# Pooling 2x2 blocks by two additions instead of one reduction, with the sums taken on the way

## The diff under test

The pooled chunk was one reduction over 2x2 blocks followed by a scaling and centring. It becomes the addition of two rows (with twice the shift added, but for chunk 0), then, in three parts, one for each channel of a partition, the addition of neighbouring columns, which also writes the part's sum. Pooled values stay four times as large, and the factor goes into later scales. The sums of the parts replace GpSimd's running sums and the 384-element reductions for the shift and for the channel sums. Chunk 0 is centred after its shift is known, as before, with three new small factors. In the opening's table some squares of ScalarE go to later slots and the second norm product of VectorE goes from slot 4 to slot 2; the steady table keeps its slots (its chunks are only numbered anew).

```diff
-    first = Plan(slots=19, pools={0: 0, 2: 1, 6: 2, 7: 3, 9: 4, 10: 5, 11: 6, 13: 7}, shift=3,
-                  squares={2: 0, 5: 1, 7: 2, 8: 3, 9: 4, 10: 5, 13: 6, 15: 7},
-                  stats=8, group=0, split_gram=0, t={1: 0, 2: 1, 5: 2}, norms={1: 0, 4: 1, 5: 2},
+    first = Plan(slots=19, pools={0: 8, 2: 9, 6: 10, 7: 11, 9: 12, 10: 13, 11: 14, 13: 15}, shift=3,
+                  squares={2: 8, 6: 9, 7: 10, 8: 11, 10: 12, 11: 13, 14: 14, 15: 15},
+                  stats={}, group=0, split_gram=0, t={1: 0, 2: 1, 5: 2}, norms={1: 0, 2: 1, 5: 2},
...
-            def channel_sums_of(s, j):
-
-                pool.wait_ge(centred, NCH * s.b + j + 1)
-                if j == 0:
-                    wait_count(pool, channel_summed, s.b)
-                    nc.gpsimd.tensor_copy(pooled_sum[:, :], pooled[:, j % 2, :]).then_inc(chunk_summed, 1)
-                else:
-                    pool.wait_ge(chunk_summed, NCH * s.b + j)
-                    nc.gpsimd.tensor_tensor(pooled_sum[:, :], pooled_sum[:, :], pooled[:, j % 2, :], ALU.add)\
-                        .then_inc(chunk_summed, 1)
...
-                quads = xs[:, slot(s, j), :].rearrange("p (r a c w) -> p r c a w", a=POOL, w=POOL, c=W // POOL)
-                nc.vector.tensor_reduce(dst, quads, AX.XY, ALU.add).then_inc(pool_taken, 1)
+                wait_count(dve, centred, NCH * s.b + j)
+                wait_count(dve, channel_summed, s.b)
+                rows = xs[:, slot(s, j), :].rearrange("p (r a w) -> p r a w", a=POOL, w=W)
+                half = halves[:, :].rearrange("p (r w) -> p r w", w=W)
+                if j == 0:
+                    nc.vector.tensor_tensor(half, rows[:, :, 0, :], rows[:, :, 1, :], ALU.add).then_inc(pool_taken, 1)
+                else:
+                    nc.vector.scalar_tensor_tensor(out=half, in0=rows[:, :, 0, :], scalar=pair_shift,
+                                                   in1=rows[:, :, 1, :], op0=ALU.add, op1=ALU.add).then_inc(pool_taken, 1)
                 dve.wait_ge(pool_taken, NCH * s.b + j + 1)
+                couples = halves[:, :].rearrange("p (t n w) -> p t n w", t=NT, w=POOL)
+                for t in range(NT):
+                    last = nc.vector.scalar_tensor_tensor(
+                        out=dst[:, t * PCH:(t + 1) * PCH], in0=couples[:, t, :, 0], scalar=1.0, in1=couples[:, t, :, 1],
+                        op0=ALU.mult, op1=ALU.add, accum_out=chunk_sums[:, NT * j + t:NT * j + t + 1])
+                last.then_inc(quads_taken if j == 0 else centred, 1)
                 if j == 0:
-                    nc.vector.tensor_reduce(chunk_sum, dst, AX.X, ALU.add).then_inc(chunk_sum_ready, 1)
-                else:
-                    centre(s, j)
+                    dve.wait_ge(quads_taken, s.b + 1)
+                    nc.vector.tensor_reduce(chunk_sum, chunk_sums[:, 0:NT], AX.X, ALU.add).then_inc(chunk_sum_ready, 1)
...
-                centre(s, 0)
-
-            def centre(s, j):
-                dst = pooled[:, j % 2, :]
-                nc.vector.tensor_scalar(dst, dst, 1.0 / (POOL * POOL), neg_shift[:, s.parity:s.parity + 1],
-                                        ALU.mult, ALU.add).then_inc(centred, 1)
+                shift = neg_shift[:, s.parity:s.parity + 1]
+                nc.vector.tensor_scalar(pair_shift, shift, float(POOL), None, ALU.mult)
+                nc.vector.tensor_scalar(sum_shift, shift, float(CH), None, ALU.mult)
+                nc.vector.tensor_scalar(quad_shift, shift, float(POOL * POOL), None, ALU.mult).then_inc(factors_ready, 1)
+                dve.wait_ge(factors_ready, s.b + 1)
+                first_quads = pooled[:, 0, :]
+                nc.vector.tensor_scalar(first_quads, first_quads, quad_shift, None, ALU.add).then_inc(centred, 1)
+                dve.wait_ge(chunk_sum_ready, s.b + 1)
+                nc.vector.tensor_scalar(chunk_sums[:, 0:NT], chunk_sums[:, 0:NT], sum_shift, None, ALU.add)\
+                    .then_inc(sums_taken, 1)
...
-                dve.wait_ge(chunk_summed, NCH * (s.b + 1))
-                nc.vector.tensor_reduce(channel_sums, pooled_sum[:, :].rearrange("p (t n) -> p t n", t=NT), AX.X,
-                                        ALU.add).then_inc(channel_summed, 1)
+                dve.wait_ge(centred, NCH * (s.b + 1))
+                dve.wait_ge(sums_taken, s.b + 1)
+                nc.vector.tensor_reduce(channel_sums, chunk_sums.rearrange("p (j t) -> p t j", t=NT), AX.X, ALU.add)\
+                    .then_inc(channel_summed, 1)
```

More of the change, by code:

```diff
@@ L53, in __init__, with turned @@
             self.proj, self.value, self.splits = proj, value, splits
[L55 to L63, removed]
+        def turned(self, u):
+            return sum(v <= u for v in self.turns)
@@ L64, in conv_attention_program @@
+    steady = Plan(slots=UNITS, pools={0: 8, 3: 9, 6: 10, 9: 11, 10: 12, 14: 13, 17: 14, 20: 15}, shift=3,
+                  squares={4: 8, 7: 9, 9: 10, 14: 11, 15: 12, 19: 13, 20: 14, 22: 15},
+                  turns={5: 8, 7: 9, 9: 10, 12: 11, 14: 12, 17: 13, 20: 14, 22: 15},
+                  grams={8: 8, 9: 9, 12: 10, 15: 11, 16: 12, 20: 13, 22: 14, 23: 15},
+                  stats={23: 2}, group=1, split_gram=3, t={6: 0, 9: 1, 10: 2}, norms={7: 0, 10: 1, 11: 2},
                   scores={10: 0, 11: 1, 12: 2}, logits=15, softmax=17, proj=19,
@@ L65, in conv_attention_program @@
                   value=21, splits={})
-    first = Plan(slots=19, pools={0: 0, 2: 1, 6: 2, 7: 3, 9: 4, 10: 5, 11: 6, 13: 7}, shift=3,
-                  squares={2: 0, 5: 1, 7: 2, 8: 3, 9: 4, 10: 5, 13: 6, 15: 7},
-                  turns={5: 0, 7: 1, 8: 2, 9: 3, 11: 4, 12: 5, 15: 6, 16: 7},
-                  grams={7: 0, 8: 1, 9: 2, 10: 3, 13: 4, 15: 5, 17: 6, 18: 7},
-                  stats=8, group=0, split_gram=0, t={1: 0, 2: 1, 5: 2}, norms={1: 0, 4: 1, 5: 2},
+    catch_up = Plan(slots=UNITS, pools={0: 8, 3: 9, 6: 10, 9: 11, 10: 12, 14: 13, 17: 14, 20: 15}, shift=3,
+                  squares={4: 8, 7: 9, 9: 10, 14: 11, 15: 12, 19: 13, 20: 14, 22: 15},
+                  turns={5: 8, 7: 9, 9: 10, 12: 11, 14: 12, 17: 13, 20: 14, 22: 15},
+                  grams={8: 8, 9: 9, 12: 10, 15: 11, 16: 12, 20: 13, 22: 14, 23: 15},
+                  stats={23: 2}, group=1, split_gram=3, t={6: 0, 9: 1, 10: 2}, norms={7: 0, 10: 1, 11: 2},
+                  scores={10: 0, 11: 1, 12: 2}, logits=15, softmax=17, proj=19,
+                  value=21, splits={})
@@ L71, in conv_attention_program @@
+    first = Plan(slots=19, pools={0: 8, 2: 9, 6: 10, 7: 11, 9: 12, 10: 13, 11: 14, 13: 15}, shift=3,
+                  squares={2: 8, 6: 9, 7: 10, 8: 11, 10: 12, 11: 13, 14: 14, 15: 15},
+                  turns={5: 8, 7: 9, 8: 10, 9: 11, 11: 12, 12: 13, 15: 14, 16: 15},
+                  grams={7: 8, 8: 9, 9: 10, 10: 11, 13: 12, 15: 13, 17: 14, 18: 15},
+                  stats={}, group=0, split_gram=0, t={1: 0, 2: 1, 5: 2}, norms={1: 0, 2: 1, 5: 2},
                   scores={3: 0, 6: 1, 7: 2}, logits=8, softmax=13, proj=14,
@@ L96, in conv_attention_program @@
         xT = sb("xT", [P, 2, 2 * C], F32R)
-        diag = sb("diag", [P, 2, P])
-        pooled_sum = sb("pooled_sum", [P, NT * PCH])
+        halves = sb("halves", [P, NT * CH // POOL])
         w_full = sb("w_full", [P, NT, NT, KQ])
@@ L105, in conv_attention_program @@
         squares = sb("squares", [P, NT * CH], mybir.dt.bfloat16)
-        small = sb("small", [P, 103])
+        small = sb("small", [P, 119])
+        diag = work[:, 0:2 * P].rearrange("p (n e) -> p n e", n=2)
         st = work[:, 0:C].rearrange("p (b e) -> p b e", b=NT)
@@ L125, in conv_attention_program @@
         neg_shift = cols(2)
+        pair_shift = cols(1)
+        quad_shift = cols(1)
+        sum_shift = cols(1)
+        chunk_sums = cols(NCH * NT)
+        rstd_g = cols(1)
         ones_col = cols(1)
@@ L129, in conv_attention_program @@
         sum_squares = cols(NCH)
[L130 to L135, removed]
         rstd = cols(1)
@@ L138, in conv_attention_program @@
         negmean = cols(2)
-        delta = cols(1)
         newton_a = cols(6)
+        all_squares, all_sums, mean2, var = [newton_a[:, 2 + n:3 + n] for n in range(4)]
+        gmv = newton_a[:, 2:4]
         w_sums = cols(12)
@@ L147, in conv_attention_program @@
         row_cols = small[:, cursor[0] - 12:cursor[0] - 3]
-        sums3 = cols(3)
+        sums3, delta, mv = norm_b[:, 0:NT], norm_b[:, NT:NT + 1], norm_b[:, NT + 1:NT + 3]
         twos = cols(1)
@@ L151, in conv_attention_program @@
         neg_max, exp_sum = newton_a[:, 0:NT], newton_a[:, NT:2 * NT]
[L152 to L158, removed]
+        kq_bias = small[:, 98:104].rearrange("p (s b) -> p s b", s=2)
+        kq_bias_flat = small[:, 98:104]
+        assert cursor[0] <= 98, cursor
+        temp = small[:, 104:107]
+        bp = small[:, 107:110]
+        bv = small[:, 110:113]
+        bias = small[:, 113:119]
```

(122 more changed lines are left out.)

## The program it belongs to

```python
v = conv1x1(x, v_w, v_b).reshape(B, nh, hd, H * W)
x_ = x.reshape(B, C, Hd, 2, Wd, 2).mean(axis=(3, 5))
qk = conv1x1(x_, qk_w, qk_b).reshape(B, 2, nh, hd, Hd * Wd)
q, k = (qk[:, 0], qk[:, 1])
q = q / max(norm(q), EPS)
k = k / max(norm(k), EPS)
attn = softmax(einsum('bhdn,bhen->bhde', q, k) * temperature)
out = einsum('bhde,bhen->bhdn', attn, v)
y = conv1x1(out, proj_w, proj_b)

def _gn(v, G=32, eps=1e-5):       # mean and variance over each group of 12 channels
    ...
x = x + conv_attention(_gn(x), ...)
```

## Where the time went without the edit

| what | before |
|---|---|
| time, median of 3 | 1351.99 us |
| profiled execution, its time | 1352.34 us |
| its span | 1350.3 us |
| TensorE matmuls busy | 1313.5 us (97%) |
| VectorE busy | 1052.3 us (78%) |
| ScalarE busy | 872.2 us (65%) |
| GpSimd busy | 235.5 us (17%) |
| pooling reductions on VectorE (128) | 223.2 us, 1744 ns each |
| centring on VectorE (128) | 54.1 us, 423 ns each |
| GpSimd's sums (16 copies, 112 additions) | 28.6 and 194.8 us |
| TensorE busy, 0 to 60 us (six stretches of 10 us added) | 38.23 us |
| TensorE busy, 60 to 80 us | 11.01 us |
| TensorE busy, 200 to 283 us | 82.95 us |
| VectorE busy, 60 to 80 us | 19.38 us |
| chain that ended last, by engine | PE 87%, DVE 7%, issue 3%, ACT 2% |
| pooling line in that chain | 3% of the span |

### Its profile

The page is one execution under the profiler, slowest core; times in us unless marked ns, Lnnn a source line. Parts: engine busy times, 40 slices in busy tenths (PEclk is TensorE's granted clock), DMA queues, the critical chain, the costliest instruction groups (busy, mean ns, idle before and its releaser), DMA issues.

```text
span 1350.3 us, 20538 instructions
## 1 busy us (share of the span) xinstructions
PE 1313.5 (97%) x7275; PEld 1136.8 (84%) x7275; DVE 1052.3 (78%) x2258; ACT 872.2 (65%) x1385; POOL 235.5 (17%) x152
## 2 busy tenths in 40 slices
PE   5689999999999999999999999999999999999999
PEld 4668888888888888888888888888888888888887
DVE  7987878787987878888787988778888787985632
ACT  6556766757667566765757667566765757666454
POOL 3311212112111112212112211112212112210000
PEclk9879999999999999999999999999999999999999
DMA  9324554544545445553544545444553544542223
GB/s 341 93 81 141 162 169 139 157 163 148 172 155 152 150 148 161 164 169 136 160 163 146 175 154 161 133 154 161 165 169 135 159 164 146 174 154 92 77 103 126
DMA packets 109717, 205.03 MB, mean 152 GB/s; under 512 B 10032, under 2 KB 11184, under 8 KB 109616
## 3 DMA queue, kind: packets, MB, share of 16 engines
q1 hardware_dynamic: 109616, 203.73, 46.8%
HBM read 103.03 MB, written 100.66 MB: 151 GB/s over the span
## 4 chain that ended last, share of the span: by engine, by line
PE 87%; DVE 7%; issue 3%; ACT 2%; DMA 0%; ACTq 0%; DVEq 0%
PE main L414 18%; PE main L416 17%; PE main L415 17%; DVE pooled L894 3%; PE bank_f L543 3%; PE bank_f L467 3%; PE bank_c L414 2%; PE gram_a L481 2%; PE bank_c L416 2%; PE bank_c L415 2%; PE bank_d L414 2%; PE bank_d L416 2%; PE bank_d L415 2%; ACT x_hi L683 2%; PE bank_d L543 1%
## 5 line engine op out<-in xcount | busy, mean ns | idle before, releaser
L692 ACT ACTIVATE staged<-main,small 128x512 f32<-128x512 f32 x384 | 262.8, 688 | 366.9 <-PE main L416 349.7
L414 PE MATMUL main<-x_hi,m_hi 128*128 128x512 f32 x1152 | 470.4, 408 | 0.7 <-DVE m_lo L1078 0.7
L416 PE MATMUL main<-x_hi,m_lo 128*128 128x512 f32 x1152 | 451.0, 392 | 0.0
L415 PE MATMUL main<-x_lo,m_hi 128*128 128x512 f32 x1152 | 450.3, 391 | 0.0
L880 DVE SCALAR_TENSOR_TENSOR x_lo<-xs,small,x_hi 128x1536 fp32r<-128x1536 f32 x128 | 238.4, 1863 | 136.3 <-ACT x_hi L683 136.3
L383 POOL TENSOR_TENSOR pooled_sum<-pooled_sum,pooled 128x384 f32<-128x384 f32 x112 | 194.8, 1739 | 716.8 <-DVE pooled L910 716.7
L416 PEld LDWEIGHTS main<-x_hi,m_lo 128*128 128x128 f32 x1152 | 216.3, 188 | 47.8
L414 PEld LDWEIGHTS main<-x_hi,m_hi 128*128 128x128 f32 x1152 | 217.1, 188 | 39.5 <-DVE m_lo L1078 0.9
L415 PEld LDWEIGHTS main<-x_lo,m_hi 128*128 128x128 f32 x1152 | 217.4, 189 | 38.3
L894 DVE TENSOR_REDUCE pooled<-xs 128x384 f32<-128x1536 f32 x128 | 223.2, 1744 | 26.4 <-DMA xs<-x 26.4
L704 ACT ACTIVATE squares<-xs,small 128x1536 bf16<-128x1536 f32 x128 | 201.1, 1571 | 0.1
(11 more groups left out here) (205 smaller groups left out, 2094.9 us busy)
## 6 DMA issues: line engine op xcount, KB each, us to landing
xs<-x SPq DMA_DIRECT2D x128, 768.0 KB, 5.5
y<-staged SPq DMA_DIRECT2D x384, 256.0 KB, 3.4
xs<-L_conv_qk_w SPq DMA_DIRECT2D x1, 1152.0 KB, 14.1
xs<-L_conv_v_w SPq DMA_DIRECT2D x1, 576.0 KB, 14.4
xs<-L_conv_proj_w SPq DMA_DIRECT2D x1, 576.0 KB, 10.9
small<-L_conv_temperature SPq DMA_DIRECT2D x4, 0.4 KB, 9.1
small<-L_conv_qk_b SPq DMA_DIRECT2D x2, 1.5 KB, 7.2
small<-L_conv_v_b SPq DMA_DIRECT2D x1, 1.5 KB, 5.3
```

What stands on the lines that cost most here:

```text
L414: nc.tensor.matmul(dst, lhs[0], rhs[0], start=start, stop=False, skip_group_check=skip)
L415: nc.tensor.matmul(dst, lhs[0], rhs[1], start=False, stop=False, skip_group_check=skip)
L416: return nc.tensor.matmul(dst, lhs[1], rhs[0], start=False, stop=stop, skip_group_check=skip)
L692: nc.scalar.activation(staged[:, u % STAGES, :], main_bank[u % 3][:, :], ACT.Identity, bias=bias[:, NT * s.parity + o:NT * s.parity + o + ...
```

## Timing with the edit

The edit hardly moved the run time (-0.47%).

The changed kernel takes 1346.73 us (median of 5 runs, 1345.25 to 1347.69), the kernel before, run beside it, 1352.62 us (5 runs, 1351.62 to 1353.85). The ratio is 0.9953, with a 95% interval of 0.9941 to 0.9965: about 0.5%, or 5.9 us, faster.

What follows compares the result with a forecast made beforehand. The prediction took TensorE to bound the body, so VectorE counted only where it held TensorE up. About 3.3 us from the opening plus about 2 us from the body gave 1346.5 us, range 1341.5 to 1352.0 us.

Steps and rivals of the forecast that it cites:

- The body gains about 2 us: Shift matmul's weight load at image starts: sum about 0.6 us sooner, saving perhaps 0.25 us in about nine images.
- VectorE's saving in the opening is about 3.3 us, and it reaches the end: Image 0's pooling and centring: about 1.85 us, 0.25 us less, for about 13 of the opening's 16 pools.
- The strongest way to the other side: VectorE's accumulated sums cost about 0.3 us each extra; a pool takes 2.6 us, kernel near 1359 us; slower: 0.09.
- GpSimd's sums release nobody, dropping them gives nothing by itself: GpSimd's sums: they release nobody on the path, so dropping them alone gives no gain.
- The small sums and factors of the first chunk roughly cancel: First chunk, VectorE's work in the opening: its small sums and factors roughly cancel, so no gain or loss counted.

## Looking back

### Why the prediction came out as it did

The predicted 1346.5 us met the measured 1346.73 us, but through two terms that were both off, in opposite directions: the opening was to give about 3.3 us and gave about 1.5, the body was to give about 2 us and gave 4.45. That the sum came so close is luck.

**The main cause: TensorE no longer waits, once for each of 13 images, for the sum from which an image's shift is made.** Before the change the weight load of that small matmul waited 0.47 us, 13 times, 6.1 us in all; it cost TensorE 0.32 us each time (0.69 against 0.37 us from the matmul ahead to the one behind), and the image's period went from 80.96 to 80.64 us. The body between the first unit and the last evacuation became 4.45 us shorter, of 5.94 us for the whole. Two runs show it from both sides. With only this sum taken over 384 values again in the changed kernel, the 13 waits returned and it took 1350.64 us beside 1352.98 for the kernel before. With only this sum shortened to 32 values in the kernel before, the waits went and it took 1349.21 us beside 1353.24, with the old pooling and GpSimd's sums in place; its body was 3.87 us shorter. The remaining 0.6 us of the body's gain is not traced to a cause.

**"The body gains about 2 us": right mechanism, size too small.** The prediction saw the stall in one image, took nine images from the pooling line's share in the chain of waits, and 0.25 us for each, for which no row stands. It was 13 images at 0.32 us (0.30 by the kernel with only the sum shortened, 3.87 us over 13). A share printed as a whole 3% does not give the count. The chain itself, listed over the body, has the long sum in it 13 times, once for each of these images, and the list of waits of the weight loads has the count and the total in one line. The step also left out how close the race was: the short sum is ready only about 0.05 us before TensorE comes for it (177.65 and 177.70 us).

**"VectorE's saving in the opening is about 3.3 us, and it reaches the end": the saving for each pool was too small, the passing on was wrong.** A pooled chunk came down from 2.11 to 1.68 us, so 0.43 us and not 0.25 was saved: the three parts with their sums took 0.64 us (14.94 to 15.58), and each accumulator read, 0.08 us, ran beside the next part. The Trainium skill, VectorE: DVE Perf Modes, section Two Vector instructions with no wait between them, says that an operation that writes out its accumulator is two instructions; the trace agrees, with a DVE_READ_ACCUMULATOR row of 0.08 us behind each part. The strongest way to the other side, 0.3 us for each sum, did not come about.

Thirteen such savings would be 5.6 us. ScalarE's first scaled copy of image 0's Gram matrix did start 3.27 us sooner (37.43 to 34.16 us). But the first scores were then read 0.38 us later than before (48.41 to 48.79), though TensorE had finished them 2.47 us sooner (47.22 to 44.75), and the first unit began only 1.49 us sooner (the four executions with the new pooling have it at 90.07 to 91.67 us, the four with the old at 92.30 to 94.18). The windows of 4 us show the stretch (window, its length, busy us of PE, PEld, DVE, ACT and POOL with counts, granted clock, share and GB/s of the DMA). Before:

```profile
46.00:50.00 4.00, 4.00 (x37) 4.00 (x37) 3.96 (x9) 4.00 (x8) 4.00 (x4) 1.00 0.00 0
50.00:54.00 4.00, 3.12 (x24) 2.64 (x23) 3.93 (x9) 2.37 (x4) 1.65 (x2) 1.00 0.00 0
```

After:

```profile
46.00:50.00 4.00, 1.67 (x14) 1.50 (x14) 3.93 (x16) 3.01 (x6) 1.10 (x1) 1.00 0.00 0
50.00:54.00 4.00, 4.00 (x23) 3.90 (x22) 3.65 (x9) 0.00 (x0) 0.00 (x0) 0.60 0.00 0
```

TensorE, which had work all through 46 to 50 us before, now stands idle for 2.3 of these 4 us, waiting for VectorE to read the first scores; and behind the pause its granted clock is 0.60 over the next 4 us, most of that time at the lower of its two levels, 1.2 GHz, where it was 1.00 before. What stood in front of the scores on VectorE is partly the second norm product, which the new table puts there. Yet with that product back in its old slot the first unit began at 91.67 us and the kernel took 1346.42 us beside 1352.98, the same within its interval: TensorE finished block 1's scores 1.02 us sooner, but then waited 1.03 us ahead of block 2's matmuls, which took 2.88 us, not 1.50, at a granted clock of 0.75 between 54 and 60 us where the change has 0.98. Two small operations of VectorE ahead of the first scores were also stretched by GpSimd's subtractions (0.73 and 1.09 us, against 0.42 and 0.23 with GpSimd held back); holding GpSimd back let the first unit begin 0.74 us sooner, at 1345.89 us for the kernel, which its interval does not separate from the change.

Where the gain was lost can be read from the rows. When TensorE had finished block 2's scores, the last of image 0, the change was only 0.19 us ahead (56.18 us, before 56.37). From there to the first unit it needed 34.63 to 34.64 us in all four executions with the new pooling and 35.92 to 36.09 us in the four with the old: about 1.3 us were gained there each time. So what else the openings differ in arose ahead of block 2's scores; how the loss there divides between order, clock and collision was not settled. Behind them VectorE's pooling no longer sets the pace alone: the chain of waits between 56 and 92 us went for 23.4% through the pooling reduction before, and after the change for 9.6% through ScalarE's squares and 8.7% through its high parts of the image.

**"GpSimd's sums release nobody, dropping them gives nothing by itself": right.** With seven of eight of them cut from the kernel before, it took 1353.59 us beside 1352.98 (ratio 0.9995 to 1.0014), and the 13 waits stayed.

**"The small sums and factors of the first chunk roughly cancel": right for image 0.** Its second chunk is begun at 9.57 us instead of 9.60.

An attempt to take the wait away by moving the shift one slot later in the kernel before failed: it took 1365.82 us beside 1352.98, since the transposes of the chunk then waited about 1 us for its centring in 14 images.

### What to carry to other kernels

An engine that shows 99.9% busy can still lose time once for each iteration. Here TensorE was shown as busy for 82.95 of 83 us (200 to 283 us) and lost 0.32 us in them: the unit's matmuls are 0.39 us long and start 0.23 us apart, so most of the stall lay under the tail of the matmul ahead. It stands in the waits of the weight loads, with its count. Where a small result crosses from one engine to another in every iteration, shortening just the last operation ahead of it (here a reduction of 0.55 us) can be worth more than making the whole stage lighter. Time saved in a chain of several engines is not added up: ask at the next meeting point which engine now comes first, and what its pause does to its clock.

### What had not been expected of the hardware

A VectorE operation on 128x3 values took 1.09 us while GpSimd was subtracting tensors, and 0.23 us without it; in the trace with the second norm product of the opening back in its old slot, which has the same collision, a 768-element addition took 1.97 us where the others of its kind take 1.01. The Trainium skill, SBUF — State Buffer, section Who interferes with whom, says that VectorE and GpSimd share one pair of ports under an exclusive lock; the rows agree, as the stretch is about the same 0.9 us for the small operation and the large one. GpSimd paid too: in the rows, the one that starts second is held up. In the kernel before its additions took 1.00 us beside the pooling reduction. Where VectorE's 1536-element subtraction had begun 0.16 us ahead, the addition took 2.53 us and VectorE its usual 1.81; where the addition had begun 0.31 us ahead, it took 1.02 us and VectorE 2.33 (timelines of DVE and POOL):

```profile
142.78 1.81 DVE L880 SCALAR_TENSOR_TENSOR x_lo<-xs,small,x_hi 128x1536 fp32r<-128x1536 f32 x1
142.94 2.53 POOL L383 TENSOR_TENSOR pooled_sum<-pooled_sum,pooled 128x384 f32<-128x384 f32 x1 [13.72 <-DVE pooled L910]
...
189.14 1.02 POOL L383 TENSOR_TENSOR pooled_sum<-pooled_sum,pooled 128x384 f32<-128x384 f32 x1 [3.91 <-DVE pooled L910]
189.45 2.33 DVE L880 SCALAR_TENSOR_TENSOR x_lo<-xs,small,x_hi 128x1536 fp32r<-128x1536 f32 x1
```

In the body this cost nothing that could be measured: with most of GpSimd's sums cut from the kernel before, its body stayed at 1254.83 us, against 1254.76.

One and the same opening need not take one and the same time: with the opening of the kernel before unchanged, the first unit began at 92.30, 92.34 and 94.18 us in three executions, and the granted clock between 42 and 46 us was 1.00 in the first and 0.70 in the last. The body was steady to about 0.1 us (1250.30 to 1250.40 us in the three runs that kept the short sum and the new pooling), so gains of the body can be read from single traces, and gains of the opening under 2 us can not. The spread arises ahead of block 2's scores; what lies between them and the first unit was steady within 0.2 us for each pooling.
